# Order of transfers, of combined weights and of the last layer's second half in a one-core perceiver block

**Profiler page.** The page is one execution under the profiler, slowest core; times in us unless marked ns, Lnnn a source line. Parts: engine busy times, 40 slices in busy tenths (PEclk is TensorE's granted clock), DMA queues, the critical chain, the costliest instruction groups (busy, mean ns, idle before and its releaser), DMA issues.

```text
span 354.8 us, 6191 instructions
## 1 busy us (share of the span) xinstructions
PE 343.3 (97%) x2345; PEld 299.6 (84%) x2345; DVE 191.4 (54%) x420; ACT 129.7 (37%) x272; POOL 93.2 (26%) x79
## 2 busy tenths in 40 slices
PE   7999899999999999999999999999999999889994
PEld 5899798999999999999999989989877977546583
DVE  3964554434624525435335355246866867876646
ACT  3431223453333324233233346553326433352500
POOL 1454700280320420510500538570000001313000
PEclk9999999999999999999999999999999999999999
DMA  7999343956655244244253475998949300610001
GB/s 241 380 284 232 89 130 123 244 172 170 233 162 157 67 122 127 65 139 109 65 175 81 117 266 128 294 408 334 247 181 396 151 0 2 241 59 0 2 0 59
DMA packets 30488, 57.24 MB, mean 161 GB/s; under 512 B 11008, under 2 KB 14464, under 8 KB 29184
## 3 DMA queue, kind: packets, MB, share of 16 engines
q1 hardware_dynamic: 27920, 54.67, 49.6%
q10 hardware_dynamic: 2544, 2.25, 2.3%
HBM read 37.11 MB, written 4.06 MB: 116 GB/s over the span
## 4 chain that ended last, share of the span: by engine, by line
PE 86%; DVE 7%; DMA 3%; ACT 2%; issue 1%; SPq 0%; ACTq 0%; DVEq 0%
PE ps L1192 59%; PE ps L1319 8%; PE ps L1357 4%; PE ps L1507 4%; PE ps L1331 2%; DMA klat<-klst 2%; PE ps L1485 2%; DMA raw<-in_ctxT 1%; PE ps L1469 1%; PE ps L1470 1%; PE ps L1229 1%; DVE hl L899 1%; PE ps L1412 1%; PE ps L1230 1%; DVE kst L855 1%
## 5 line engine op out<-in xcount | busy, mean ns | idle before, releaser
L477 POOL TENSOR_TENSOR hl<-raw,hh 128x512 fp32r<-128x512 f32 x24 | 31.8, 1342 | 104.1 <-DVE hh L843 104.1
L657 ACT ACTIVATE pr<-ps,small 128x544 f32<-128x544 f32 x32 | 22.9, 715 | 87.1 <-DVE small L932 80.9
L932 DVE TENSOR_REDUCE small<-ps 128x1 f32<-128x544 f32 x32 | 23.1, 723 | 54.6 <-PE ps L1192 54.6
L1192 PE MATMUL ps<-wvh,hh 128*128 128x384 f32 x128 | 44.6, 348 | 0.3 <-ACT v L618 0.2
L1192 PE MATMUL ps<-wvh,hl 128*128 128x384 f32 x128 | 43.0, 336 | 0.0
L1192 PE MATMUL ps<-wvl,hh 128*128 128x384 f32 x128 | 43.0, 336 | 0.0
L1192 PE MATMUL ps<-hh,wkh 128*128 128x512 f32 x84 | 34.0, 405 | 0.3 <-DVE hl L899 0.3
L1319 PE MATMUL ps<-pt,v 128*96 128x128 f32 x256 | 33.2, 272 | 0.0
L1192 PE MATMUL ps<-hl,wkh 128*128 128x512 f32 x84 | 32.9, 391 | 0.0
L1192 PE MATMUL ps<-hh,wkl 128*128 128x512 f32 x84 | 32.8, 390 | 0.0
L1319 PEld LDWEIGHTS ps<-pt,v 128*96 128x96 f32 x256 | 29.7, 163 | 0.1
(11 more groups left out here) (203 smaller groups left out, 753.3 us busy)
## 6 DMA issues: line engine op xcount, KB each, us to landing
wo<-in_wob SPq DMA_DIRECT2D x4, 2048.0 KB, 8.7
raw<-in_ctxT SPq DMA_DIRECT2D x28, 256.0 KB, 4.1
kt<-kst SPq DMA_DIRECT2D x16, 384.0 KB, 4.0
kt<-kst SPq DMA_DIRECT2D x16, 256.0 KB, 3.7
wq<-in_wqT SPq DMA_DIRECT2D x3, 1024.0 KB, 14.7
woxr<-in_woxT SPq DMA_DIRECT2D x3, 1024.0 KB, 9.2
wqb<-in_wqbn SPq DMA_DIRECT2D x1, 3072.0 KB, 11.9
kt<-kst SPq DMA_DIRECT2D x16, 128.0 KB, 4.2
```

The lines of the kernel that those rows point to most:

```text
L477: pool.tensor_tensor(hl[par][:, k, :], raw[:, k, :], hh[par][:, k, :], ALU.subtract).then_inc(s_ctx_low, 1)
L657: act.activation(probs(g, 0, KEYS).rearrange("p (a k) -> p a k", a=2), ps[:, sbank(g):sbank(g) + 2, 0:HALF], ACT.Exp, bias=nm[:, g:g + 1], ...
L932: dve.tensor_reduce(nm[:, g:g + 1], ps[:, sbank(g):sbank(g) + 2, 0:HALF], AX.XY, ALU.max, negate=True).then_inc(s_negmax, 1)
L1192: mm = pe.matmul(o, w, m, start=first and i == 0, stop=last and i == 2)
```

**Starting point.**

| | before |
|---|---|
| time, median of 3 | 355.21 us |
| the profiled execution's time / its span | 356.59 / 354.8 us |
| TensorE busy | 343.3 us (97%) |
| VectorE, ScalarE, GpSimd busy | 191.4, 129.7, 93.2 us |
| chain that ended last | PE 86%, DVE 7%, DMA 3%, ACT 2%, issue 1% |
| granted TensorE clock | full in all 40 slices |

**Computes.**

```python
x = x + xattn(layernorm(x), ctx, Wq, Wk, Wv, Wo)      # 8 batches, 512 context keys + 32 own keys, 16 heads of 96
x = x + mla(layernorm(x), wq_a, wq_b, wkv_a, wkv_b, wo)
x = x + layernorm(x) @ weight.T + bias

def mla(x, ...):                                       # 32 heads
    q = rms_norm(x @ wq_a.T) @ wq_b.T                  # 128 + 64 (rotary) per head
    k_nope, v = split(rms_norm(x @ wkv_a.T) @ wkv_b.T)
    scores = (q_nope @ k_nope.T + rope(q_pe) @ rope(k_pe).T) * scale
    return (softmax(causal(scores)) @ v) @ wo.T        # wo: 32 heads x 128 -> 512
```

**Modification.** Four orders are changed, and the end of the kernel is cut finer.

- SyncE sends batch 1's context load (`context(1)`) behind the latents' keys (`klat`) rather than ahead of them.
- The load of the last part of the output weights (`wo3`), and `wf16` behind it, wait for `weighted(0)` rather than for the last queries.
- On TensorE `combine(0)` goes behind `queries(4)`, next to `combine(1)`, and `combine(4)` behind `latent_scores(1)`, next to `combine(5)`; VectorE's `combined_low(4)` goes behind the masks.
- At the end the second token tile is turned into two banks, and its copy, its low half and its matmuls go in two halves. The first tile's last addition goes ahead of them, the second tile's root and bias behind them. The root of one column takes one instruction less.

```diff
--- before.py
+++ after.py
@@ -326,6 +326,10 @@
 
             return pr[:, S * g + first:S * g + last]
 
+        def last_turned(i):
+
+            return ps[:, (B_PROJ + 1, B_LAT)[i], 0:TOK].rearrange("p (k c) -> p k c", k=2)
+
         OPIECES = 1 + OG
         def vbank(b, par, i):
 
@@ -370,11 +374,11 @@
                                  ).then_inc(s_latent_values[par], 16)
 
             keys(0, 0)
-            context(1)
             for m in range(NK):
                 sp.wait_ge(s_klst_low, m + 1)
                 for r, g, at, n in blocks_of(m):
                     sp.dma_start(bits(klat[at:at + n, :, g, :]), bits(klst[r:r + n, :, m, :])).then_inc(s_klat, 16)
+            context(1)
             sp.wait_ge(s_klat, 16 * 6)
             latent_keys(0, 0)
             for m in range(0, QTILES, 2):
@@ -461,7 +465,7 @@
             sp.dma_start(wo1[:], A["wob"][:, 8:16, :]).then_inc(s_wo[1], 16)
             sp.wait_ge(s_latents, TT)
             sp.dma_start(wo2[:], A["wob"][:, 16:24, :]).then_inc(s_wo[2], 16)
-            sp.wait_ge(s_queries, 2 * NQUAD)
+            sp.wait_ge(s_weighted, 1)
             sp.dma_start(wo3[:], A["wob"][:, 24:32, :]).then_inc(s_wo[3], 16)
             sp.dma_start(wf16[:], A["wfT"]).then_inc(s_wf, 16)
             for t in range(TT):
@@ -803,9 +807,12 @@
             weighted_high(1)
             for p in range(13, NPAIR):
                 combined_high(p)
-            for t in range(TT):
-                root(6 + t, t, t + 1)
-                turn_out(2, B_PROJ, x3h, t, t + 1)
+            root(6, 0, 1)
+            turn_out(2, B_PROJ, x3h, 0, 1)
+            root(7, 1, 2)
+            for i in range(2):
+                act.wait_ge(s_xn_turned, 2 * TT + 2 + i)
+                act.copy(x3h[:, 2 * i:2 * i + 2, P:TOK], last_turned(i)).then_inc(s_xnT, 1)
 
         @block.vector
         def _(dve):
@@ -821,8 +828,11 @@
                 va, sd, rr, nt = (c[:, lo:hi] for c in cols)
                 dve.wait_ge(s_sd, n)
                 link(dve.reciprocal(rr, sd))
-                link(dve.tensor_tensor(nt, rr, rr, ALU.mult))
-                link(dve.tensor_tensor(nt, nt, va, ALU.mult))
+                if hi - lo == 1:
+                    link(dve.scalar_tensor_tensor(out=nt, in0=va, scalar=rr, in1=rr, op0=ALU.mult, op1=ALU.mult))
+                else:
+                    link(dve.tensor_tensor(nt, rr, rr, ALU.mult))
+                    link(dve.tensor_tensor(nt, nt, va, ALU.mult))
                 link(dve.tensor_scalar(nt, nt, -0.5, 1.5, ALU.mult, ALU.add))
                 link(dve.tensor_tensor(rr, rr, nt, ALU.mult))
 
@@ -1142,11 +1152,11 @@
             rope(7)
             total(0)
             total(1)
-            combined_low(4)
             back(0)
             back(1)
             mask(2)
             mask(3)
+            combined_low(4)
             combined_low(5)
             weighted_low(0)
             combined_low(6)
@@ -1175,13 +1185,25 @@
 
                 dve.tensor_scalar(xn[:, t, :], xs[:, t, :], mv[:, t, 0:1], None, ALU.subtract).then_inc(s_xn, 1)
                 dve.tensor_scalar(va[:, t:t + 1], mv[:, t:t + 1, 1], LN_EPS, None, ALU.add).then_inc(s_var, 1)
-                inverse_root(6 + t, t, t + 1)
-                turn_low(2, B_PROJ, x3h, x3l, t, t + 1)
-                link(dve.tensor_tensor(xs[:, t, :], xs[:, t, :], bias[:], ALU.add))
-            for t in range(TT):
+                if t == 0:
+                    inverse_root(6, 0, 1)
+                    turn_low(2, B_PROJ, x3h, x3l, 0, 1)
+                    link(dve.tensor_tensor(xs[:, 0, :], xs[:, 0, :], bias[:], ALU.add))
+
+            def finish(t):
+
                 dve.wait_ge(s_product, 2 * TT + t + 1)
                 dve.scalar_tensor_tensor(out=xs[:, t, :], in0=ps[:, B_S + t, :], scalar=rr[:, t:t + 1],
                                          in1=xs[:, t, :], op0=ALU.mult, op1=ALU.add).then_inc(s_residual, 1)
+
+            finish(0)
+            for i in range(2):
+                c = slice(2 * i, 2 * i + 2)
+                dve.wait_ge(s_xnT, 2 * TT + 2 + i)
+                dve.tensor_tensor(x3l[:, c, P:TOK], last_turned(i), x3h[:, c, P:TOK], ALU.subtract).then_inc(s_xnT_low, 1)
+            inverse_root(7, 1, 2)
+            link(dve.tensor_tensor(xs[:, 1, :], xs[:, 1, :], bias[:], ALU.add))
+            finish(1)
 
         @block.tensor
         def _(pe):
@@ -1560,16 +1582,16 @@
             turn_keys()
             queries(2)
             queries(3)
+            queries(4)
             combine(0)
-            queries(4)
             combine(1)
             latent_scores(0)
             combine(2)
             combine(3)
             for q in range(5, NQUAD):
                 queries(q)
+            latent_scores(1)
             combine(4)
-            latent_scores(1)
             combine(5)
             weighted(0)
             combine(6)
@@ -1595,18 +1617,33 @@
                 else:
                     product(1, t, 0, HP)
             pe.wait_ge(s_wf_exact, 1)
-            for t in range(TT):
-                c = slice(P * t, P * t + P)
-                if t == 1:
-                    turn(2, B_PROJ, 1, 2)
-                pe.wait_ge(s_xnT, 2 * TT + t + 1)
-                for half in (x3h, x3l):
-                    if half is x3l:
-                        pe.wait_ge(s_xnT_low, TT + t + 1)
-                    for k in range(KC):
-                        mm = pe.matmul(ps[:, B_S + t, :], half[:, k, c], wf[:, k, :],
-                                       start=(k == 0 and half is x3h), stop=(k == KC - 1 and half is x3l))
-                mm.then_inc(s_product, 1)
+
+            def feed(t, half, k):
+
+                return pe.matmul(ps[:, B_S + t, :], half[:, k, P * t:P * t + P], wf[:, k, :],
+                                 start=(k == 0 and half is x3h), stop=(k == KC - 1 and half is x3l))
+
+            pe.wait_ge(s_xnT, 2 * TT + 1)
+            for k in range(KC):
+                feed(0, x3h, k)
+            pe.wait_ge(s_xnT_low, TT + 1)
+            for k in range(KC):
+                mm = feed(0, x3l, k)
+            mm.then_inc(s_product, 1)
+            pe.wait_ge(s_xn, 3 * TT)
+            for k in range(KC):
+                tr = pe.transpose(last_turned(k // 2)[:, k % 2], xn[:, 1, P * k:P * k + P], ident[:])
+                if k % 2:
+                    tr.then_inc(s_xn_turned, 1)
+            for k in range(KC):
+                if k % 2 == 0:
+                    pe.wait_ge(s_xnT, 2 * TT + 2 + k // 2)
+                feed(1, x3h, k)
+            for k in range(KC):
+                if k % 2 == 0:
+                    pe.wait_ge(s_xnT_low, TT + 2 + k // 2)
+                mm = feed(1, x3l, k)
+            mm.then_inc(s_product, 1)
 
 
 def lay_out(a):
```

**After the run.** The edit saved 0.66% of the run time.

The kernel after takes 353.0 us (median of 8, 352.72 to 354.0), the kernel before 355.77 us beside it (median of 8, 354.65 to 356.08). The ratio is 0.9934, 95% interval 0.9921 to 0.9947. It compares the means of the executions (353.16 and 355.52 us), so the gain is 2.35 us, between 1.9 and 2.8; the medians lie 2.8 us apart.

What follows compares the result with a forecast made beforehand. TensorE was taken to bound the kernel (97% busy). The terms -1.6 - 1.4 - 0.3 + 0.65 - 0.3 summed to -2.95 us, so 352.3 us, range 351.2 to 354.1.

Steps and rivals of the forecast that it cites:

- Loads and instructions: Inside weighted(0): TensorE's stall, taken for an instruction fetch behind wo3 and wf16, vanishes when they load later; 1.4 us gained.
- Front: Latents' start: with keys ahead of batch 1's context, they land some 3 us sooner and TensorE's query-copy wait goes; 1.6 us gained.
- Joins: Combines on TensorE: two together take 1.87 us, one alone 1.01; two joins give 2 x 0.15 = 0.3 us gained.
- Copy of the last queries: At latent_scores(1): combine(4) no longer covers this copy, so TensorE must wait for it; 0.65 us lost.
- End: Kernel's tail: halved and reordered, one 0.75 us addition leaves, but root and bias enter; 0.3 us gained.
- The rival: Fetch stall moves to the later load, front wait stays: 355.3 us, not faster; within 0.3% given 0.11, slower 0.02.

**Why the prediction was right, and which of its terms were off.**

The forecast was 352.3 us, 2.9 us below the 355.21 us of the kernel before, from five terms. The measured change is 2.35 us less (ratio 0.9934; medians 353.0 against 355.77 us). **Main cause:** two loads of 2.5 MB in all no longer stand in the way of TensorE's instructions. Their move alone took 1.5 us off (ratio 0.9958), and putting them back early in the changed kernel cost 0.9 us. The second cause is the context load of 1 MB that no longer goes ahead of the latents' keys: 0.75 us when done alone (interval 0.2 to 1.2).

- **Loads and instructions (said: 1.4 us gained).** Right in mechanism and nearly in size. With the loads early, four kernels (before; before with the context load moved; before with the new end; after with these loads put back) stopped ahead of the same instruction, the last weight load of `weighted(0)`, and resumed 6.99 to 7.18 us after the load's issue; and the 16 KB packet of instructions that comes there started 3.8 to 4.0 us after `latent_scores(1)` began, against 0.4 to 1.0 us without a load. With only 0.5 MB in flight there was no stall. With the old order of work the early loads cost 1.56 to 1.75 us in the traces; behind the new wait for the query copy, which covers part of the stall, 0.96 us. The sum added this term and the copy's wait as if each had its full size; the two overlap, though only in a kernel that has both the stall and the new order.
- **Front (said: 1.6 us gained).** This is the term that was mis-sized: it measured 0.75 us. The mechanism held: the keys land 2.6 us after issue rather than 5.2, and TensorE's wait for the query copy is gone. But 1.6 us was the wait of one execution. Three other executions with the context still ahead of the keys had 1.0, 0.4 and 0.3 us. It is the gap between two arrivals that both move from run to run. When TensorE starts the latents late, because the last constant (`bias`) lands late, the old order hides that lateness in its wait (0.4 us of wait where the start was 0.35 us later than before), and the new order pays for it.
- **Joins (said: 0.3 us gained).** The first join, `combine(0)` beside `combine(1)`, gave 0.33 us, more than twice the 0.15 us said for one: besides one pair at 1.87 us instead of 2 x 1.01, one change between kinds of matmul goes, whose first group takes 0.55 us rather than 0.36.
- **Copy of the last queries (said: 0.65 us lost).** It cost 0.7 us as a wait, and the second join (`combine(4)` beside `combine(5)`, behind `latent_scores(1)`) as a whole 0.61 us: with it undone in the changed kernel, the stretch from `queries(5)` to the first `product` took 16.46 us rather than 17.07. So the two joins together are a gain of 0.33 us and a loss of 0.61 us in the traces. The time does not show this loss: with the second join undone the mean was 353.17 us, against 353.16.
- **End (said: 0.3 us gained).** The stretch from the addition of tile 1's product to the end of the span takes 8.53 to 8.54 us in every trace with the new end and 8.91 to 8.94 with the old one; timed alone it can't be told from nothing (ratio 0.9999, interval 0.9981 to 1.0018).

By stages of the traces the terms are now 0.7 (front) + 0.33 (first join) + (1.75 - 0.61) (loads, less the second join) + 0.4 (end) = 2.6 us, within the measured 1.9 to 2.8. The 0.7 is the least certain of them: it is a difference of means of four executions each. Counted from the first matmul behind the turning of `xn`, at which the front's stretch begins, it is 1.1 us, and the sum 3.0. That the forecast's total came within 0.6 us of the measured one is in part luck: the front term was too large by 0.5 to 0.9 us, and the others together too small by some 0.5 (loads less second join 1.14 us rather than 0.9, first join 0.33 rather than 0.15, end 0.4 rather than 0.3). The rival, a stall that moves to the late loads and a front wait that stays, did not happen: no TensorE row of issue is left behind the late load, where the matmuls are long, and the `qT` transfers that collide with the delayed context (5.4 us to landing) are read much later.

On sharing, the Trainium skill ("DMA: Bandwidth & Descriptors", section "Queues, rings and completion order") says that each DMA engine takes turns between its queues, a packet at a time, and puts a packet at some 9 to 17 descriptors. In the trace of the kernel before 22 rows of 16 KB took 89.2% of 16 engines in 1 us, about 0.65 us each, while the instructions' row came 3.4 us late. If each such row of the profile is a packet in that sense, the rule alone gives a wait of about one, 0.65 us, and the trace does not agree; if several rows make up one, the wait can be longer. In the traces of the four kernels with the stall, five rows of the load run ahead of the instructions' row on the engine that carries it, as far as ends and starts that meet tell (2 MB in 16 KB rows are 8 for each of 16 engines): more than one, and less than all. Why it is five no run here tells.

That the packet feeds TensorE is inferred, not shown by a releaser. It rests on three things: such packets come in step with the count of TensorE's instructions in all eight traces (at the 4261st to 4292nd matmul or weight load without a load in flight, the 4412th to 4438th behind 2.5 MB); with the loads early TensorE goes on 1.4 to 1.5 us after this packet's end in all four kernels; and without the 2.5 MB ahead of it there is no stall. The other packet of instructions near it, of 8 KB, is ruled out, as with the loads late it comes at 314.19 us, after `weighted(0)` is long over.

**What to carry to other kernels.**

A TensorE gap without a releaser, inside a run of very short matmuls and while megabytes are being loaded, can be an instruction fetch: look at the instruction rows of the DMA queues, and start the load where the matmuls are long. Here the stall needed both one place in the list of instructions and a load ahead of the packet. Small transfers with a waiter go ahead of a large one without. Before a wait of a front stage is booked as gain, ask whether it absorbs an earlier arrival that varies; one profile gives one sample of it. And a short product that looks like filler may be what covers a copy.

**What the runs showed of the hardware.**

- One instruction packet of 0.02 MB ran for 0.88 us of one DMA engine (5.5% of 16 engines in 1 us). Behind 2.5 MB of loads it started 3.0 to 3.4 us late, behind 0.5 MB 1.3 us.
- TensorE stopped ahead of the same instruction and went on 6.99, 6.99, 7.09 and 7.18 us after the issue of the 2 MB load in four different kernels.
- The last constant's load landed 8.4 to 9.6 us after its issue in eight kernels that do not differ there, and TensorE waited 0 to 1.5 us for it.
